# Three recurrent layers and an attention on one core: single-pass transposes and a shared image column in place of plain matmuls in the attention

### Which function is being tuned?

```python
x = x + gated_recurrence(x, cond)          # L0
x = x + tanh_recurrence(x, cond, Wx, Wh, b)   # L1
x = x + tanh_recurrence(x, cond, Wx, Wh, b)   # L2
# L3: 16 heads of 32 channels, S = 512 words, one image row
q, k_word, v_word = split(x @ c_attn_w + c_attn_b)
k = concat([cond @ uk_w.T + uk_b, k_word])     # 1 + S keys
v = concat([cond @ uv_w.T + uv_b, v_word])
scores = q @ k.T / sqrt(32)
scores = where(kj <= qi + 1, scores, -10000.0) + concat([0, mask])
out = softmax(scores) @ v
x = x + (out @ c_proj_w + c_proj_b)
```

### What was edited?

The far and image columns (`extras`) are turned by a transpose into partitions 0 to 7 of the bank; the copy after it moves them to their own partitions. For the query blocks 0 to 2 the image key becomes column 0 of the turned keys `kT`, which get a width of 1 + 512, and the scores' matmul yields the image's score as its first column; only query block 3, whose 512 scores fill a bank, still has the image matmul, one in place of four. The residual is no longer added by matmuls in the projection: a new job `rows` in bank 6 transposes the four blocks of x (for all but the last batch row), VectorE writes the sum with the bias in x's own place, and the projection's eviction adds that.

```diff
+ROWS_OF_LAST = {2: [("rows", 0)], 5: [("rows", 1)], 6: [("rows", 2)], 9: [("rows", 3)]}
...
+    if u and l in ROWS_OF_LAST:
+        jobs += [(u - 1, *job) for job in ROWS_OF_LAST[l]]
...
+    def keys_of(qc):
+
+        return slice(0 if qc < QC - 1 else 1, 1 + P * (qc + 1))
...
                 elif kind == "proj":
                     pe.wait_ge(s.weighed_kept, HG * (u + 1))
-                    mm = project(bank, u, c, range(HG), True)
+                    mm = project(bank, u, c, range(HG), False)
+                elif kind == "rows":
+                    for k in range(KC):
+                        mm = pe.transpose(bank[:, k * P:(k + 1) * P], mem.X[:, k, u, c * P:(c + 1) * P], mem.ident[:, :])
...
-                    pe.matmul(mem.banks[g][:, 0:n], mem.qT[rows, hg % 2, qc * P:(qc + 1) * P],
-                              mem.kT[rows, hg % 2, 0:n], start=True, stop=True).then_inc(s.scores_done, 1)
+                    pe.matmul(mem.banks[g][:, 0:keys.stop - keys.start], mem.qT[rows, hg % 2, qc * P:(qc + 1) * P],
+                              mem.kT[rows, hg % 2, keys], start=True, stop=True).then_inc(s.scores_done, 1)
...
-                for qc in range(QC):
-                    mm = pe.matmul(bank[:, at + HPG * qc:at + HPG * (qc + 1)],
-                                   mem.qT[:, hg % 2, qc * P:(qc + 1) * P], mem.k_image[:, u, hg, :],
-                                   start=True, stop=True, skip_group_check=True)
-                return mm
+                return pe.matmul(bank[:, at:at + HPG], mem.qT[:, hg % 2, T - P:T], mem.k_image[:, u, hg, :],
+                                 start=True, stop=True, skip_group_check=True)
...
-                        mm = pe.matmul(bank[FAR * qc:FAR * qc + EXTRAS * HPG, 0:P],
-                                       mem.extras[:, v % RING, :], mem.ident[:, :], start=True, stop=True,
-                                       skip_group_check=True)
+                        mm = pe.transpose(bank[0:EXTRAS * HPG, 0:P], mem.extras[:, v % RING, :], mem.ident[:, :])
...
-                act.wait_ge(s.image_in, i + 1)
+                if qc == QC - 1:
+                    act.wait_ge(s.image_in, i // QC + 1)
...
-                        nc.scalar.copy(mem.probs_extra[rows, qc, :], bank[rows, 0:P])
+                        nc.scalar.copy(mem.probs_extra[rows, qc, :], bank[0:EXTRAS * HPG, 0:P])
...
-                    ins = nc.vector.tensor_scalar(mem.kT[:, c % 2, :], bank[:, :], mem.biasT[:, col:col + 1],
+                    nc.vector.tensor_copy(mem.kT[:, c % 2, 0:1], mem.k_column[:, c, u:u + 1])
+                    ins = nc.vector.tensor_scalar(mem.kT[:, c % 2, 1:1 + T], bank[:, :], mem.biasT[:, col:col + 1],
                                                   None, ALU.add)
...
+                elif kind == "rows":
+                    ins = keep_rows(u, c, bank)
                 else:
-                    ins = keep_rows(u, c, bank)
+                    dve.wait_ge(s.product_kept, place[u, "rows", c] + 1)
+                    rows = mem.X[:, :, u, c * P:(c + 1) * P]
+                    ins = nc.vector.tensor_tensor(rows, bank[:, :].rearrange("p (k c) -> p k c", k=KC), rows, ALU.add)
...
-                dve.wait_ge(s.image_kept, i // QC + 1)
-                nc.vector.scalar_tensor_tensor(out=mem.neg_max[:, slot, :], in0=mem.minima[:, slot, :],
+                if qc < QC - 1:
+                    nc.vector.tensor_scalar(mem.neg_max[:, slot, :], mem.minima[:, slot, :],
+                                            mem.neg_hidden[:, u % 2, qc:qc + 1], None, ALU.min)
+                else:
+                    dve.wait_ge(s.image_kept, i // QC + 1)
+                    nc.vector.scalar_tensor_tensor(out=mem.neg_max[:, slot, :], in0=mem.minima[:, slot, :],
```

More of the change, by code:

```diff
@@ L510 @@
 HIGHEST = 3.0e38
-TRI = [0, P, 3 * P, 6 * P, 10 * P]
+TRI = [0, 1 + P, 2 + 3 * P, 3 + 6 * P, 3 + 10 * P]
 RING = 4
@@ L634, in _ @@
             for hg in range(HG):
+                col = BIAS_AT["uk_b"] + hg
+                nc.vector.tensor_scalar(mem.k_column[:, hg, :], mem.banks[4][:, B * hg:B * (hg + 1)],
+                                        mem.biasT[:, col:col + 1], None, ALU.add)
                 for g in range(HPG):
                     rows = slice(HD * g, HD * (g + 1))
-                    col = BIAS_AT["uk_b"] + hg
                     nc.vector.tensor_scalar(mem.k_image[rows, :, hg, g], mem.banks[4][rows, B * hg:B * (hg + 1)],
@@ L733, in scores @@
                 u, hg, qc = unit(i)
-                n = P * (qc + 1)
+                keys = keys_of(qc)
                 if qc == 0:
@@ L857, in keep_turn @@
                         rows = slice(FAR * qc, FAR * qc + EXTRAS * HPG)
-                        nc.scalar.copy(mem.probs_extra[rows, qc, :], bank[rows, 0:P])
+                        nc.scalar.copy(mem.probs_extra[rows, qc, :], bank[0:EXTRAS * HPG, 0:P])
                         if image_of(v) is not None:
                             nc.scalar.copy(image_scores(image_of(v)),
-                                           bank[:, 2 * P:2 * P + HPG * QC]).then_inc(s.image_kept, 1)
+                                           bank[:, 2 * P:2 * P + HPG]).then_inc(s.image_kept, 1)
                         nc.scalar.copy(mem.shareT[:, v // QC % 2, qc * P:(qc + 1) * P],
@@ L878, in _ @@
             act.wait_ge(s.image_made, 1)
-            nc.scalar.copy(image_scores(0), mem.banks[4][:, 0:HPG * QC]).then_inc(s.image_kept, 1)
+            nc.scalar.copy(image_scores(0), mem.banks[4][:, 0:HPG]).then_inc(s.image_kept, 1)
             for i in range(UNITS + 2):
@@ L925, in scores_of @@
                     dve.wait_ge(s.exps_done, HPG * (i - RING + 1))
+                keys = keys_of(qc)
+                m = keys.stop - keys.start
                 for g in range(HPG):
@@ L928, in scores_of @@
                     nc.vector.tensor_tensor_reduce(
-                        out=mem.probs[qc][:, g, 1:1 + n], in0=mem.banks[g][:, 0:n],
-                        in1=mem.addends[:, TRI[qc]:TRI[qc] + n], scale=1.0, scalar=HIGHEST,
+                        out=mem.probs[qc][:, g, keys], in0=mem.banks[g][:, 0:m],
+                        in1=mem.addends[:, TRI[qc]:TRI[qc] + m], scale=1.0, scalar=HIGHEST,
                         op0=ALU.add, op1=ALU.min,
@@ L933, in scores_of @@
                 dve.wait_ge(s.scores_read, HPG * (i + 1))
-                dve.wait_ge(s.image_kept, i // QC + 1)
-                nc.vector.scalar_tensor_tensor(out=mem.neg_max[:, slot, :], in0=mem.minima[:, slot, :],
-                                               scalar=mem.neg_hidden[:, u % 2, qc:qc + 1],
-                                               in1=image_scores(i // QC)[:, HPG * qc:HPG * (qc + 1)],
-                                               op0=ALU.min, op1=ALU.min)
+                if qc < QC - 1:
[4 more added lines that the diff above has]
+                    nc.vector.scalar_tensor_tensor(out=mem.neg_max[:, slot, :], in0=mem.minima[:, slot, :],
+                                                   scalar=mem.neg_hidden[:, u % 2, qc:qc + 1],
+                                                   in1=image_scores(i // QC), op0=ALU.min, op1=ALU.min)
                 diag = mem.probs[qc][:, :, 1 + qc * P:1 + n]
@@ L984, in addends @@
             def addends(qc):
-                at, n = TRI[qc], P * qc
+                at, n = TRI[qc] + int(qc < QC - 1), P * qc
                 if qc:
@@ L993, in _ @@
             masked(0)
+            for qc in range(QC - 1):
+                nc.vector.memset(mem.addends[:, TRI[qc]:TRI[qc] + 1], 0.0)
             for qc in range(QC):
@@ L1035, in image_in @@
                 pool.wait_ge(s.image_kept, i // QC + 1)
-                nc.gpsimd.tensor_copy(mem.probs[qc][:, :, 0], image_scores(i // QC)[:, HPG * qc:HPG * (qc + 1)]).then_inc(s.image_in, 1)
+                nc.gpsimd.tensor_copy(mem.probs[qc][:, :, 0], image_scores(i // QC)).then_inc(s.image_in, 1)
             def extras_in(i):
@@ L1043, in _ @@
             for i in range(UNITS + 1):
-                if i < UNITS:
+                if i < UNITS and i % QC == QC - 1:
                     image_in(i)
@@ L1193, in build @@
         mem.k_image = sb(ctx, "k_image", [P, B, HG, HPG])
+        mem.k_column = sb(ctx, "k_column", [P, HG, B])
         mem.v_rows = sb(ctx, "v_rows", [B, D])
@@ L1210, in build @@
         mem.qT = sb(ctx, "qT", [P, 2, T])
-        mem.kT = sb(ctx, "kT", [P, 2, T])
+        mem.kT = sb(ctx, "kT", [P, 2, 1 + T])
         mem.v = sb(ctx, "v", [P, 2, QC, D])
@@ L1227, in build @@
         mem.replacing = sb(ctx, "replacing", [P, QC, P])
-        mem.image_scores = sb(ctx, "image_scores", [P, 2, HPG * QC])
+        mem.image_scores = sb(ctx, "image_scores", [P, 2, HPG])
         mem.v_extra = sb(ctx, "v_extra", [P, 2, D])
```

### What does the profiler show before the change?

The page is one execution under the profiler, slowest core; times in us unless marked ns, Lnnn a source line. Parts: engine busy times, 40 slices in busy tenths (PEclk is TensorE's granted clock), DMA queues, the critical chain, the costliest instruction groups (busy, mean ns, idle before and its releaser), DMA issues. The chain is left out here.

```text
span 3942.0 us, 171610 instructions
## 1 busy us (share of the span) xinstructions
PE 3842.5 (97%) x78004; PEld 2541.7 (64%) x78004; DVE 2347.1 (60%) x8864; ACT 1104.0 (28%) x3961; POOL 48.1 (1%) x277
## 2 busy tenths in 40 slices
PE   7999999999999999999999999999779999999998
PEld 5776667677767677777676777676435555555555
DVE  3566666666666666666666666666336566665664
ACT  2211111111111111111111111111106555555555
POOL 0000000000000000000000000000000000000000
PEclk9999999999999999999999999999979999999999
DMA  4100000000000000000000000000100000000000
GB/s 170 28 3 3 3 3 3 4 3 3 4 3 4 3 3 4 3 4 3 4 3 3 4 3 4 3 3 3 66 6 4 12 12 9 12 12 15 12 7 20
DMA packets 34254, 46.70 MB, mean 12 GB/s; under 512 B 5820, under 2 KB 22252, under 8 KB 33527
## 3 DMA queue, kind: packets, MB, share of 16 engines
q1 hardware_dynamic: 31222, 29.43, 2.4%
q10 hardware_dynamic: 2304, 6.29, 0.4%
HBM read 27.33 MB, written 8.39 MB: 9 GB/s over the span
## 5 line engine op out<-in xcount | busy, mean ns | idle before, releaser
L189 PE MATMUL bank<-wh,h 128*16 128x256 f32 (+1 forms) x16960 | 990.2, 374 | 32.4 <-ACT h L238 32.4
L167 PE MATMUL bank<-wh,h 128*8 128x256 f32 x16352 | 976.1, 379 | 9.1 <-DVE h L361 9.1
L189 PEld LDWEIGHTS bank<-wh,h 128*16 128x16 f32 (+1 forms) x16960 | 491.1, 97 | 341.3 <-ACT h L238 46.0
L167 PEld LDWEIGHTS bank<-wh,h 128*8 128x8 f32 x16352 | 444.8, 90 | 345.9 <-DVE h L361 20.1
L333 DVE STREAM_TRANSPOSE tp<-bank 128x256 f32<-128x256 f32 x512 | 230.3, 450 | 606.7 <-PE bank L167 605.1
L173 PE MATMUL bank<-wh,h 128*8 128x128 f32 x16352 | 540.0, 273 | 0.0
L173 PEld LDWEIGHTS bank<-wh,h 128*8 128x8 f32 x16352 | 447.1, 90 | 108.2
L243 ACT ACTIVATE gates_sb<-pre_sb 128x32 f32<-128x32 f32 x512 | 117.5, 229 | 1207.1 <-DVE pre_sb L335 1207.1
L208 PE MATMUL bank<-first,w_qkv 128*32 128x128 f32 x11904 | 393.2, 273 | 0.0
L208 PEld LDWEIGHTS bank<-first,w_qkv 128*32 128x32 f32 x11904 | 339.9, 110 | 64.3
L238 ACT ACTIVATE h<-sum 128x64 f32<-128x64 f32 (+1 forms) x530 | 135.1, 255 | 782.0 <-DVE sum L285 782.0
(11 more groups left out here) (139 smaller groups left out, 3241.1 us busy)
## 6 DMA issues: line engine op xcount, KB each, us to landing
xrows<-in_x_dram SPq DMA_DIRECT2D x32, 256.0 KB, 3.0
out_dram<-X SPq DMA_DIRECT2D x32, 256.0 KB, 2.6
w_qkv<-in_L_cond_c_attn_w_dram SPq DMA_DIRECT2D x1, 3072.0 KB, 17.0
w_qkv<-in_L_cond_w_W_dram ACTq DMA_DIRECT2D x4, 512.0 KB, 7.7
wh<-in_L_cond_w_W_dram ACTq DMA_DIRECT2D x4, 512.0 KB, 13.7
wx<-in_L_cond_Wx_dram SPq DMA_DIRECT2D x2, 1024.0 KB, 7.4
wh<-in_L_cond_Wh_dram SPq DMA_DIRECT2D x2, 1024.0 KB, 9.4
mask_all<-in_mask_Bx1x1xS_ff_dram SPq DMA_DIRECT2D x8, 256.0 KB, 3.5
```

Source lines behind the costliest of these rows:

```text
L167: mm = pe.matmul(mem.ps0[32 * j:32 * j + B, 0:2 * P], state[:, k, :], columns_of(mem.wh0[:, k, 0:3:2, :], j), start=(k == 0), stop=(k == K ...
L189: mm = pe.matmul(mem.ps12[32 * j:32 * j + B * len(ls), P * l0:P * l1], h12[:, k, (n - 1) % HR, l0:l1, :].rearrange("p l b -> p (l b)"), co ...
```

### How long did it take before?

| what | before |
|---|---|
| time, median of 3 runs | 3945.68 us (3940.99 to 3946.48) |
| profiled execution's own time | 3943.71 us |
| span of its trace | 3942.0 us |
| TensorE (PE) busy in the span | 3842.5 us (97%) |
| VectorE (DVE) busy | 2347.1 us (60%) |
| ScalarE (ACT) busy | 1104.0 us (28%) |

### What happened to the run time?

The kernel now needs 1.3% less time.

| | before | after |
|---|---|---|
| time, median | 3945.7 us | 3892.95 us (3889.26 to 3901.23) |
| ratio, 95% interval | 1 | 0.9872 [0.9853, 0.989] |
| span of the trace | 3942.0 us | 3887.5 us |

The kernel became 52.7 us faster (43 to 58 us by the interval), where 48 us had been forecast.

A forecast was written before the change was run, and what follows sets the result against it. TensorE was taken to bound the attention, busy 396 of 400 us. Savings of 21, 22 and 13 us make 56 us, less 8 us for hand-overs and wider scores: 48 us off 3945.7 us, forecast 3898 us, range 3880 to 3920 us.

The forecast's parts named there:

- 8 us for new hand-overs between the engines: Attention: 28 more hand-overs of bank 6, each with a VectorE eviction ahead of earlier sums, and 96 units' wider scores cost 8 us.
- What is taken off TensorE comes off the time nearly whole.: Attention: TensorE, busy 396 of 400 us, sets the pace; VectorE and ScalarE have room for what is added.
- shorter waits between the engines: Rival for the far columns: a 0.2 us TensorE slot is hidden, time within 5 us of 3893 us; no chance given.
- The far and image columns, 21 us: Extras in 128 units: a transpose of 0.144 us replaces 0.31 us, saving about 0.17 us each, 21 us.
- The image, 22 us: Image matmuls in 32 groups: two of eight records are left, saving 0.69 us each, 22 us.
- the strongest way to a slower kernel: Scores' matmuls: keys starting one column off double their 107.7 us, giving about 3998 us; chance of slower 0.03.
- The residual, 13 us less 8 us for its hand-overs: Projection, 28 of 32 chunks: four transposes replace eight residual records, saving 0.47 us each, 13 us; 8 us go against the total.

### Why was the prediction right, and which of its terms were not?

The main cause: in the attention TensorE is busy for 97.6% of the loop (974.9 of 999.2 us), and the change takes 64.6 us of busy time off it. 11.5 us of that came back as waits, so the loop lost 53.1 us and the kernel 52.7 us (3945.7 to 3892.95, ratio 0.9872 [0.9853, 0.989]). Some 5 us of the loop's 53.1 are not the change but fewer stretches of low granted clock in the trace after. The forecast was 56 us off TensorE less 8 us for new hand-overs between the engines, 3898 us. Point by point:

- **"What is taken off TensorE comes off the time nearly whole."** Right for the two parts that are plain removals. With the far and image columns alone put back to a plain matmul the kernel took 3928.92 us, 36 us more, and PE's work in the loop rose by 36.6 us at the same idle time. With the three image matmuls alone put back on TensorE, while the shorter work of the other engines stayed, it took 3919.08 us, 26 us more. That separates the cause from its rival, shorter waits between the engines: the idle time hardly moved in either run (35.1 and 34.9 us against 35.8).
- **The far and image columns, 21 us: too small, 36 us measured.** The prediction took 0.31 us for the removed plain matmul less 0.144 us for a transpose in its place, and left the instructions beside it as they were. That last step failed. Added up over the loop's timeline from start to start, waits left out, the far columns' own records went from 40.3 us with the plain matmul to 21.3 us with the transpose, 19 us and close to the forecast. But the transpose ahead of them went from 29.9 to 18.0 us over the 128 units (0.23 against 0.13 us in the step that was looked at), another 12 us, and the image's and the rows' records behind them lost 4 us (0.24 against 0.14 us for an image matmul). The price of a transpose was an average too: this one adds 0.11 us ahead of an image matmul and 0.20 us ahead of the scores.
- **The image, 22 us: about right, 26 us measured**, of which about 3 us are a lower granted clock in that run's trace. The scores' additional column is all but free: 108.6 us in place of 107.7 for all scores. This also decides against the strongest way to a slower kernel that was named, scores twice as dear because the keys start one column off.
- **The residual, 13 us less 8 us for its hand-overs: nothing measured.** With the residual alone put back into the projection the kernel took 3891.24 us, the same as 3892.95 within the uncertainty. The 13 us off TensorE were nearly right, 10.6 us by the timelines (6.4 us by its busy time). The failed step is the 8 us for the hand-overs, a number that was worked out from no row: with the new job the loop has 10.6 us more idle time, and some 3 us more of busy time where transposes end in a wait. The risk was named rightly, an eviction on VectorE (its emptying of the bank) ahead of the sums of an earlier unit, but not its size: it eats the whole part. VectorE's program has the rows' eviction before the sums, so it waits for TensorE's transposes at the end of the step, and TensorE then waits 0.5 us for the shares at 14 places and before 7 projections for the weighted group (the attention's product, which VectorE has to empty first). With the eviction moved behind both, and nothing else changed, the kernel took 3882.12 us: 10.8 us less, with 25.6 us of idle time in place of 35.8.

The errors have opposite signs, 15 us too little for the first part and at least 5 us too much for the net of the third, and so it is in part luck that the total came closer than its terms. Put back one by one, the parts changed the loops by +35.9, +23.3 and -4.2 us, 55.0 us together against 53.1 us for the whole change. With the stretches of low granted clock taken off, at an estimated 1.8 us for each 20 us at 0.91 of full speed, it is about 50 against 48 us. By the times the three come to 36 + 26 - 2 = 60 us, with some 9 us of uncertainty on each.

The Trainium skill, "TensorE: Matmul & The Clock Gate", Part 4 (PE-mode transpose), gives about 275 ns for a 128x128 transpose inside one kernel, with figures for bf16. This trace, in float32, comes near it as to one record (283 ns on the mean for 1280 of them), but that record overlaps its neighbours: what one adds is 184.0 / 1280 = 0.144 us on the mean, and the forecast went by that.

### What carries over to other kernels?

Where one engine is busy for 97% of a stage, price a removal by the distance from start to start on its timeline, with both neighbours included, and expect it to come off whole. A new job that two engines share has a second price: look where its eviction stands in the program order of the other engine, and put it behind everything that the first engine waits for next. Here that order alone was worth 10.8 us, as much as the new job took off TensorE.

### What did the runs show of the hardware that was not expected?

- In float32 a transpose behind a transpose started 0.11 to 0.17 us after it, while a plain matmul behind a transpose started 0.20 to 0.26 us after (the shares' transpose and then the far columns, 8 columns of weights in both cases). Whether the change of mode or the partitions written make the 0.10 us wasn't tried. An image matmul (128 columns of weights, 4 moving) behind the far columns' transpose started 0.11 us after, so it isn't every plain matmul; a score's matmul (32 rows of weights) there started 0.20 us after.
- TensorE's granted clock fell for short times in the loop. In the trace before, by stretches of 20 us, one of them behind its neighbour and then the other four:

```profile
3420.00:3440.00 20.00, 19.76 (x154) 10.64 (x157) 11.50 (x35) 9.92 (x32) 0.94 (x6) 1.00 0.08 15
3440.00:3460.00 20.00, 20.00 (x143) 10.81 (x136) 11.92 (x37) 9.70 (x33) 0.63 (x4) 0.91 0.05 14
2960.00:2980.00 20.00, 19.14 (x117) 9.99 (x118) 12.35 (x42) 13.47 (x43) 0.94 (x6) 0.91 0.01 2
3680.00:3700.00 20.00, 19.76 (x157) 10.49 (x156) 11.63 (x33) 7.85 (x29) 0.62 (x4) 0.91 0.00 1
3880.00:3900.00 20.00, 16.68 (x196) 11.22 (x198) 12.98 (x40) 13.71 (x43) 1.25 (x8) 0.91 0.05 14
3900.00:3920.00 20.00, 17.21 (x156) 11.02 (x149) 10.08 (x27) 11.82 (x39) 1.06 (x4) 0.91 0.01 2
```

The two in the trace after:

```profile
2960.00:2980.00 20.00, 19.02 (x132) 10.51 (x134) 12.28 (x40) 12.48 (x40) 0.88 (x5) 0.91 0.01 2
3836.00:3856.00 20.00, 14.88 (x184) 9.99 (x184) 14.61 (x49) 17.15 (x57) 0.88 (x5) 0.91 0.01 2
```

Around the two in the middle of the loop before (3440 and 3680 us) PE was busy nearly throughout, so no long idle time preceded the fall. The same six matmuls of the hidden job (L706) took 4.54 us at 3443.51 and 2.84 us elsewhere, at 2960.93: part of them ran at 1.2 GHz in place of 2.4. Ahead of them stood transposes, the eight image matmuls of 4 columns, and a matmul of 8 rows. The trace after has no such stretch between the opening of its loop and its end. What makes the clock fall there stays open: with three of the four image matmuls put back there is one near 3795 us, but the kernel with the rows emptied last, which has only the one, has such a stretch near 2998 us.
